# Tails interleaved with the next group's tiles, routers by group, and causal attention in head pairs

### Which function is being tuned?

```python
def _layernorm(x, axis=-1, eps=1e-05):
    m = jnp.mean(x, axis=axis, keepdims=True)
    v = jnp.var(x, axis=axis, keepdims=True)
    return (x - m) / jnp.sqrt(v + eps)
...
    # L0_ffn
    h = jax.nn.gelu(jnp.einsum('lne,he->lnh', x, proj1) + proj1_bias, approximate=False)
    out = jnp.einsum('lnh,eh->lne', h, proj2) + proj2_bias
...
    # L1_ffn, E = 8 experts; the first NL = 2 have low-rank additions to gate, up and down
    mid = jax.nn.silu(gate) * up
    out = jnp.einsum('ebtf,efd->ebtd', mid, Wd)
    out = out.at[:NL].add(jnp.einsum('ebtf,efr,erd->ebtd', mid[:NL], Da, Db))
    return jnp.einsum('bte,ebtd->btd', weights, out)
...
    # L2_ffn, weights quantised to -1, 0, 1
    hidden = jax.nn.sigmoid(x1) * x2
    return _bitlinear(hidden, w3)
...
    # L3_attn, 16 heads of 16 features in 4 groups, 16 sequences of 128 tokens
    scores = jnp.einsum('bqgsd,bkgd->bgsqk', q, k) * scale
    causal = jnp.arange(n)[:, None] < jnp.arange(n)[None, :]
    scores = jnp.where(causal, -jnp.inf, scores)
    attn = jax.nn.softmax(scores, axis=-1)
    ctx = jnp.einsum('bgsqk,bkgd->bqgsd', attn, v)
    return ctx @ Wo + bo
...
    # L3_ffn, 16 experts and a shared one
    topk_w, topk_ids = jax.lax.top_k(routing_weights, TOP_K)
    acc = acc + (h @ w2_e.T).astype(jnp.float32) * coef[:, None]
    out = shared + sparse_out.astype(x.dtype)
```

### What does the change do?

The tail's steps become separate calls. In the Gelu, ternary and both expert stages they are placed among the tiles of the next group, the transposes go to other banks than y, and loops over groups are written out. VectorE adds Gelu's bias. In the ternary stage ScalarE makes the rounded halves that VectorE made. The routers work on one group at a time, for the groups after the first among the tiles of the group before, and VectorE makes the mask of owners from the identity. The zone stage begins with the tiles of the experts without low-rank additions. The coefficient's product is a step of its own in one bank. Causal attention takes two head groups at a time: their score products alternate, their weighted sums are cut in halves that alternate, and there are six buffers of probabilities in place of three. No two stages of the list follow each other here, so no tail crosses a stage's end.

```diff
+    def dve_take(self, dve, g, n, bias=None):
+
+        c, nc = self.core, self.core.nc
+        self.x_rows_ready(dve, g, n - g)
+        for h in range(2):
+            last = nc.vector.tensor_tensor(
+                c.xs[:, 2 * h:2 * h + 2, :], c.bank[6 + h][:, :].rearrange("p (i d) -> p i d", i=2),
+                c.x[:, g * GB + 2 * h:g * GB + 2 * h + 2, :], ALU.add)
+        last.then_inc(self.y_free, 1)
+        if bias is not None:
+            link = Chain(dve, self.chain_dve)
+            dve.wait_ge(self.y_free, n + 2)
+            for h in range(2):
+                last = nc.vector.tensor_tensor(c.xs[:, 2 * h:2 * h + 2, :], c.xs[:, 2 * h:2 * h + 2, :],
+                                               bias.unsqueeze(1).to_broadcast([P, 2, D]), ALU.add)
+            link.after(last)
+            link.restart()
+        dve.sem_inc(self.y_ready, 1)
...
+    def pe_turn(self, pe, n, k, bank):
+
+        c, nc = self.core, self.core.nc
+        pe.wait_ge(self.xn_ready, n + 1)
+        for i in range(GB):
+            last = nc.tensor.transpose(bank[:, i * P:(i + 1) * P], c.xn[:, i, k * P:(k + 1) * P],
+                                       c.ident[:, :])
+        last.then_inc(self.xps_ready, 1)
+
...
-            def group(g, ahead):
-                tail.pe_may_write(pe, g + n0)
-                for q in range(2):
-                    nc.tensor.matmul(c.bank[6 + q][:, :], c.ones[0:1, :], b2[0:1, :],
-                                     start=True, stop=False, skip_group_check=True)
-                for j in range(HC):
-                    if j + 2 < HC:
-                        up(g, j + 2)
-                    pe.wait_ge(h_ready, g * HC + j + 3)
-                    c.alone(pe)
-                    for i in range(GB):
-                        last = nc.tensor.matmul(tail.y_bank(i), h[:, j % 2, i * P:(i + 1) * P],
-                                                w2[:, j, :], start=False, stop=j == HC - 1,
-                                                skip_group_check=True)
-                    last.then_inc(h_used, 1)
-                pe.wait_ge(h_used, g * HC + HC + 2)
-                pe.sem_inc(tail.y_ready, 1)
-                if ahead is not None:
-                    up(ahead, 0)
-                    up(ahead, 1)
-                tail.pe(pe, g + n0)
...
+            for q in range(ALL):
+                g, j = divmod(q, HC)
+                if q + 2 < ALL:
+                    up(q + 2)
+                pe.wait_ge(h_ready, q + 3)
+                if j == 0:
+                    tail.pe_may_write(pe, n0 + g)
+                for i in range(GB):
+                    last = nc.tensor.matmul(tail.y_bank(i), h[:, q % 2, i * P:(i + 1) * P], w2[:, j, :],
+                                            start=j == 0 and i % 2 == 0, stop=j == HC - 1,
+                                            skip_group_check=True)
+                last.then_inc(h_used, 1)
+                if j in (3, 4) and tail.late(g):
+                    tail.pe_half_copied(pe, n0 + g - 2, j - 3)
+                    tail.pe_turn(pe, n0 + g - 1, j - 3, turned[j - 3])
...
+def make_owners(nc, dve, link, ident, pick, who, E, widths):
+
+    rows = 3 * QUAD
+    link.after(nc.vector.tensor_tensor(pick, ident[0:rows, 0:QUAD], ident[0:rows, QUAD:2 * QUAD], ALU.add))
+    link.after(nc.vector.tensor_tensor(pick, pick, ident[0:rows, 2 * QUAD:rows], ALU.add))
+    at = e = 0
+    for experts, width in widths:
+        units = who[:, at:at + experts * width].rearrange("p (e i) -> p e i", e=experts)
+        last = nc.vector.tensor_copy(units, pick[:, e:e + experts].unsqueeze(2).to_broadcast(
+            [rows, experts, width]))
+        at, e = at + experts * width, e + experts
+    return last
...
+            tail.pe_x_ready(pe, 0, n0)
+            router.pe_begin(pe)
+            router.pe_logits(pe, 0)
+            pe.wait_ge(weights.loaded, weights.count)
+            up(0)
+            up(1)
+            router.pe_turn(pe, 0)
+            coefficients(0)
+            for q in range(ALL):
+                g, j = divmod(q, J)
+                if q + 2 < ALL:
+                    up(q + 2)
+                pe.wait_ge(h_ready, q + 3)
+                if q + 1 < ALL:
+                    coefficients(q + 1)
+                if j == 0:
+                    tail.pe_may_write(pe, n0 + g)
+                for i in range(GB):
+                    last = nc.tensor.matmul(tail.y_bank(i), h[:, q % 2, i * P:(i + 1) * P], wd[:, (j + first) % J, :],
+                                            start=j == 0 and i % 2 == 0, stop=j == J - 1, skip_group_check=True)
+                last.then_inc(h_used, 1)
+                if j in (3, 4) and tail.late(g):
+                    if j == 3 and g > 0:
+                        router.pe_copied(pe, g)
+                    tail.pe_half_copied(pe, n0 + g - 1, j - 4)
+                    tail.pe_turn(pe, n0 + g - 1, j - 3, turned)
+                if j == 5 and g + 1 < NG:
+                    tail.pe_half_copied(pe, n0 + g - 1, 1)
+                    tail.pe_x_ready(pe, g + 1, n0)
+                    router.pe_logits(pe, g + 1)
+                if j == 11 and g + 1 < NG:
+                    router.pe_turn(pe, g + 1)
...
+            router.dve_begin(dve)
+            router.dve_first(dve, 0)
+            router.dve_second(dve, 0)
+            router.dve_third(dve, 0)
+            router.dve_adapt(dve)
+            for q in range(ALL):
+                g, j = divmod(q, J)
+                dve.wait_ge(a_ready, q + 1)
+                dve.wait_ge(h_used, q + 1)
+                nc.vector.tensor_tensor(au[:, q % 2, :], a[:, q % 2, :], c.bank[2 + q % 2][:, :], ALU.mult)\
+                    .then_inc(au_ready, 1)
+                dve.wait_ge(au_ready, q + 1)
+                dve.wait_ge(c_ready, q + 1)
+                nc.vector.tensor_tensor(h[:, q % 2, :], au[:, q % 2, :], c.bank[4][:, :], ALU.mult)\
+                    .then_inc(h_ready, 1)
+                if j == 0 and g > 0:
+                    dve.wait_ge(h_used, g * J + 2)
+                    tail.dve_take(dve, g - 1, n0 + g - 1)
+                if tail.late(g):
+                    if j == 1:
+                        tail.dve_stats(dve, n0 + g - 1)
+                    if j == 2:
+                        tail.dve_norm(dve, n0 + g - 1)
+                if g + 1 < NG:
+                    if j == 6:
+                        router.dve_first(dve, g + 1)
+                    if j == 8:
+                        router.dve_second(dve, g + 1)
+                    if j == 9:
+                        router.dve_third(dve, g + 1)
...
-            nc.gpsimd.memset(who, 0.0).then_inc(who_made, 1)
-            pool.wait_ge(who_made, 1)
-            n = 1
-            for q in range(3):
...
-                nc.gpsimd.affine_select(out=rows, in_=rows, pattern=[[1, HID]], compare_op=ALU.is_ge,
-                                        fill=0.0, base=0, channel_multiplier=-I).then_inc(who_made, 1)
...
+            for q in range(ALL + 1):
+                g, j = divmod(q, J)
+                if q < ALL:
+                    act.wait_ge(s["gu_ready"], q + 1)
+                    if q >= 2:
+                        act.wait_ge(s["m_ready"], q - 1)
+                    nc.scalar.activation(a[:, q % 2, :], c.bank[q % 2][:, :], ACT.Sigmoid)\
+                        .then_inc(s["a_ready"], 1)
+                if q >= 1:
+                    act.wait_ge(s["m_ready"], q)
+                    act.wait_ge(s["h_used"], q)
+                    nc.scalar.activation(hh[:, (q - 1) % 2, :], h[:, (q - 1) % 2, :], ACT.Copy)\
+                        .then_inc(s["hh_ready"], 1)
+                if j == 1 and g + 1 < NG:
+                    round_tokens(g + 1)
...
-                    link.after(nc.vector.tensor_tensor(h[:, j % 2, :], a[:, j % 2, :],
-                                                       c.bank[2 + j % 2][:, :], ALU.mult))
-                    dve.wait_ge(s["h_used"], g * J + j + 1)
-                    link.after(nc.vector.tensor_copy(hh[:, j % 2, :], h[:, j % 2, :]))
-                    nc.vector.tensor_tensor(hl[:, j % 2, :], h[:, j % 2, :], hh[:, j % 2, :].bitcast(F32),
-                                            ALU.subtract).then_inc(s["h_ready"], 1)
...
-            def scores(g, u):
-                i, kv = u // KV, u % KV
-                tok, at = slice(i * P, (i + 1) * P), slice(kv * QUAD, kv * QUAD + HD)
-                bank = c.bank[SCORES[u % 3]]
-                pe.wait_ge(s["p_ready"], g * U + u + 1)
+            def scores(g, v):
+                pair = (2 * v, 2 * v + 1)
+                pe.wait_ge(s["p_ready"], g * U + 2 * v + 2)
                 c.alone(pe)
-                nc.tensor.matmul(bank[:, :], ident16, future16, start=True, stop=False,
-                                 skip_group_check=True)
+                for u in pair:
+                    nc.tensor.matmul(c.bank[SCORES[u % 3]][:, :], ident16, future16, start=True, stop=False,
```

(178 more changed lines are left out.)

872 lines of the change are left out of this document (483 added, 389 removed).

### What does the profiler show before the change?

How to read it: one execution, slowest core, us unless ns; L and a number is a source line. 1 busy time by engine, 2 the same in 40 slices (tenths; PEclk the granted TensorE clock), 3 DMA queues, 4 the chain that set the end, 5 groups by cost and what they waited for, 6 DMA issues and landing times. The chain is left out here.

```text
span 4907.8 us, 49606 instructions
## 1 busy us (share of the span) xinstructions
PE 3928.6 (80%) x15142; PEld 2394.6 (49%) x15158; DVE 2699.6 (55%) x5843; ACT 1556.7 (32%) x3930; POOL 216.7 (4%) x254
## 2 busy tenths in 40 slices
PE   7660866664998989989789965678688888699998
PEld 4440522222665656656545533344544445355555
DVE  4559158886776767767633257677634422322222
ACT  3321123223554545545311122366133310111111
POOL 0000000001000000000100000000000000200000
PEclk8875877776999999999989987788877877799999
DMA  1000010000000000000100000000000020000000
GB/s 50 0 17 0 8 69 0 0 0 35 1 1 1 1 1 1 1 1 35 39 0 0 0 18 0 20 0 1 11 14 0 0 90 0 0 0 0 0 0 17
DMA packets 9743, 53.31 MB, mean 11 GB/s; under 512 B 4165, under 2 KB 4566, under 8 KB 7130
## 3 DMA queue, kind: packets, MB, share of 16 engines
q1 hardware_dynamic: 9418, 48.97, 2.6%
q10 hardware_dynamic: 144, 2.10, 0.1%
HBM read 48.97 MB, written 2.10 MB: 10 GB/s over the span
## 5 line engine op out<-in xcount | busy, mean ns | idle before, releaser
L475 PE MATMUL bank<-x_cols,arena 128*128 (+1 forms) x1408 | 636.4, 595 | 12.9 <-ACT x_cols L269 8.3
L543 DVE TENSOR_TENSOR arena<-arena,bank 128x512 f32<-128x512 f32 x176 | 121.2, 689 | 672.5 <-PE bank L491 645.8
L475 PEld LDWEIGHTS bank<-x_cols,arena 128*128 128x128 f32 x1408 | 267.1, 191 | 282.7 <-issue 270.0
L2801 PE MATMUL bank<-arena 128*128 128x512 f32 x768 | 365.5, 598 | 49.4 <-DVE arena L3105 26.9
L514 ACT ACTIVATE arena<-bank 128x512 f32<-128x512 f32 x176 | 105.3, 598 | 844.2 <-PE bank L479 844.2
L491 PE MATMUL bank<-arena 128*128 128x256 f32 x1408 | 331.4, 379 | 0.0
L491 PEld LDWEIGHTS bank<-arena 128*128 128x128 f32 x1408 | 266.4, 190 | 88.5 <-issue 55.5
L1240 PE MATMUL bank<-arena,ident 128*128 128x512 f32 x256 | 168.1, 790 | 137.3 <-DVE arena L1390 137.3
L2870 PE MATMUL bank<-arena,xs 128*128 128x256 f32 x1024 | 245.1, 381 | 3.9 <-DVE xs L3075 3.9
L2973 ACT ACTIVATE arena<-bank,arena 128x128 f32<-128x128 f32 x512 | 181.3, 367 | 195.3 <-DVE arena L3135 195.3
L2811 PE MATMUL bank<-arena 128*128 128x512 f32 x384 | 202.9, 610 | 45.9 <-ACT arena L2962 35.5
(11 more groups left out here) (434 smaller groups left out, 7538.8 us busy)
## 6 DMA issues: line engine op xcount, KB each, us to landing
arena<-in_L1x_wproj SPq DMA_DIRECT2D x1, 4096.0 KB, 13.3
arena<-in_L_wg SPq DMA_DIRECT2D x1, 3584.0 KB
arena<-in_L_wu SPq DMA_DIRECT2D x1, 3584.0 KB
arena<-in_L_wd SPq DMA_DIRECT2D x1, 3584.0 KB
arena<-in_L_w SPq DMA_DIRECT2D x3, 768.0 KB
arena<-in_ctx ACTq DMA_DIRECT2D x1, 2048.0 KB, 12.5
x_rows<-in_x SPq DMA_DIRECT2D x1, 2048.0 KB, 12.2
arena<-in_L_ffn_proj SPq DMA_DIRECT2D x2, 1024.0 KB
```

Of the source, the lines that this page charges most:

```text
L475: last = nc.tensor.matmul(c.bank[bank + j % 2][:, :], weight[:, k, lo:lo + P], c.xT[:, k, bass.ds(g * GT, GT)], start=k == 0, stop=k == DC ...
L543: link.after(nc.vector.tensor_tensor(au[:, j % 2, :], a[:, j % 2, :], c.bank[2 + j % 2][:, :], ALU.mult))
L2801: last = nc.tensor.matmul(c.bank[m % 2][:, :], w[:, k, :], src[:, k, :], start=k == 0, stop=k == DC - 1)
```

### How fast was the old version?

| what | us |
| --- | --- |
| median of 3 runs (lowest, highest) | 4917.38 (4911.37, 4922.49) |
| profiled execution, its own time | 4909.58 |
| its span in the profile | 4907.8 |
| TensorE busy in the span | 3928.6 (80%) |
| VectorE busy | 2699.6 (55%) |
| ScalarE busy | 1556.7 (32%) |
| GpSimd busy | 216.7 (4%) |
| Gelu stage, 500.9 to 660.5 | 159.6 |
| zone expert stage, 2437.4 to 2851.4 | 414.0 |
| ternary stage, 3436.0 to 3559.1 | 123.1 |
| causal attention, 3559.1 to 3944.5 | 385.4 |
| top-4 expert stage, 4237.8 to 4907.8 | 670.0 |

### What happened to the run time?

Faster: a run takes 2.9% less time than it did.

The changed kernel takes 4774.05 us (median; 4771.2 to 4775.41) where the kernel before takes 4916.6 us: 142.6 us less, ratio 0.9709, 95% interval 0.9692 to 0.9726. The profiled execution took 4775.41 us, its span is 4773.7 us.

A forecast was written before the change was run, and what follows sets the result against it. The program was taken as one chain of stages, so each stage's saving comes off the end: -28, -24, -18, -22 and -76 sum to -168 us, 4917 to about 4749 us, 8 times in 10 between 4690 and 4805.

The forecast's parts named there:

- Causal attention, forecast -76 us: Causal attention: pairs share the array and hide the slow output copy; groups go from 92 to about 73 us, 19 x 4.
- roughly 30: Causal attention: projection, drain and tail, in us per group, added to VectorE's 39 us to make about 73 us.
- Ternary, forecast -24 us: Ternary stage: TensorE needs 18 us and VectorE 17 of 27 per group; with hand-overs 21 us, saving 6 x 4.
- Gelu, forecast -28 us: Gelu stage: with the tail among the next group's tiles, 39 us per group falls to 31 plus a little, 7 x 4.
- Zone experts, forecast -18 us: Zone stage: only the first group's router ahead saves some 24 us; router work and small stalls in three groups return 6.
- Top-4 experts, forecast -22 us: Top-4 stage: a shorter prelude saves some 29 us; router work and small stalls inside three groups give back 7.
- The strongest way to a slower end: Expert stages: router waits lower TensorE's clock; two or three half-speed groups return over 178 us, about 4930 us; slower 0.04.

### Why was the prediction right in sum and wrong in one stage?

The time fell from 4916.6 to 4774.05 us, 142.6 us (ratio 0.9709, 0.9692 to 0.9726); the forecast was 4749 us, within 4690 to 4805. The main cause is causal attention, whose stage went from 385.4 to 294.9 us. With its new form alone in the old kernel the stage took 294.1 us, and the kernel 4823.2 us.

The errors of the stages went both ways: ternary came out 42.5 us and zone 8.6 us worse than forecast, causal attention 14.5, top-4 5 and Gelu 4.3 us better. That the sum came within 25 us is in part luck.

- **Causal attention, forecast -76 us, measured -90.5.** The forecast named two mechanisms: pairs of head groups share the array, and pairs give the slow output copy more time to hide. Both places gave time, but hiding the copy did not take pairs. In the old kernel ScalarE copied the output of four head groups only after the next exponentials. TensorE's next weighted sum stood still for the copy, 2.32 us, and then took 1.88 us at a granted clock of 0.50, the lower level of 1.2 GHz, instead of 1.05 us; the projection behind it took 2.77 us, and 1.99 with the copy moved. Rows of the kernel before (scores and weighted sum of one head group, then the copy, the sum that waited and the projection):

```profile
3603.77 1.15 PE L1852 MATMUL bank<-arena 16*128 16x128 f32 x8
...
3605.44 1.05 PE L1871 MATMUL bank<-arena 128*32 128x512 f32 x2
...
3610.04 0.61 ACT L1937 ACTIVATE arena<-bank 128x512 f32<-128x512 f32 x1
...
3610.80 1.88 PE L1871 MATMUL bank<-arena 128*32 128x512 f32 x2 [2.32 <-ACT arena L1937]
...
3612.61 2.77 PE L1879 MATMUL bank<-arena 128*128 128x256 f32 x8
```

  Moving that copy ahead of the exponentials, and nothing else, took the old stage to 332.4 us: 53.0 us. The changed kernel has the copy ahead of a pair's exponentials too; whether pairs alone would have hidden it was not tried.

  In the changed kernel with both head groups' scores taken from one strip of rows, so that they no longer share the array, the stage took 328.5 us: 33.6 us more than the changed kernel's 294.9. Between 332.4 and 328.5 lie pairs, six buffers and shared weighted sums, and all of it brings 3.9 us, though TensorE's weighted sums fall from 18.3 to 9.3 us per group of tokens, 36 us in four. A wait that came with the pairs takes much of this back, and the granted clock is lower, 0.83 instead of 0.88. TensorE opens a pair's scores with a product of the mask (L2071) that waits for exponentials, 7.7 us per group in the changed kernel and 6.6 with scores from one strip; with one head group at a time and the copy moved it (L1849) waits for nothing, as the first two of these lines show, and the last two are the changed kernel's:

```profile
L1849 PE MATMUL bank<-arena 128*128 128x512 bf16 x12 | 5.3, 444 | 0.0
L1871 PE MATMUL bank<-arena 128*32 128x512 f32 x32 | 18.3, 661 | 0.0
```

```profile
L2071 PE MATMUL bank<-arena 128*128 128x512 bf16 x12 | 5.4, 516 | 9.7 <-ACT arena L2158 7.7 <-ACT arena L2149 1.7 <-issue 0.3
...
L2199 DVE TENSOR_REDUCE arena<-bank 128x4 f32<-128x512 f32 x16 | 10.3, 687 | 18.4 <-PE bank L2077 18.2
```

  By the code the second head group of a pair takes the score bank that the first of the pair before held, as there are three; no run tried a fourth.

  That -76 us came near is luck: the forecast kept VectorE's 39 us and added "roughly 30" that no row gives, and the two make 69 us, not the 73 it wrote (by 69 the saving would have been 92 us). VectorE does not set a group's length: it waits 18.2 us per group for scores (L2199), and when TensorE's scores took 9.6 us more, the group took 8.4 us more.

  The scores' sharing is what the Trainium skill's page "TensorEngine Tiling (Array Packing)" states under "Key Properties", that tiles in different places of the array work in parallel; the trace agrees, 1.16 us for a pair's 16 instructions in two strips of rows against 2.05 us in one.
- **Ternary, forecast -24 us, measured +18.5: the step that failed.** The forecast counted each engine's work (18 us TensorE, 17 us VectorE per group) and allowed 21 us for the hand-overs, but did not follow the order in each engine's queue. A tile is kept as a rounded half, which ScalarE now makes, and the rest, which VectorE makes. ScalarE and VectorE take the new tile's sigmoid and product before the older tile's rounding and rest, and the next up product waits for that rest: 4.14 us per tile instead of 2.88. ScalarE also stood waiting for a tail's transposes with a ready sigmoid behind them. With the older tile first the stage went from 144.3 to 117.2 us, with the column copies one tile later to 127.5, with both to 104.6. So with both the new form does bring nearly what was forecast here (21.2 us against the stage before); the order and the copies' place took it away. How much of the 21.2 us is the tail among tiles and how much the rounding on ScalarE was not separated.
- **Gelu, forecast -28 us, measured -32.3.** The mechanism held: the waits for the tail are gone, TensorE is busy 28.0 of 28.0 us and its clock went from 0.87 to 1.00. A group takes 28.4 us from tail to tail, where the forecast had 32: the bias, which TensorE added in 3.8 us per group, went to VectorE and was not counted. No run separates it.
- **Zone experts, forecast -18 us, measured -9.4.** The forecast put 24 us on a start with only the first group's router ahead; the first down product came 16.7 us earlier. TensorE waits for VectorE's sums of the low-rank additions before any up product (2438.4 us), then comes to the router's transposes only behind the up products of two tiles (2448.4 us), and then waits 2.97 us for a tile's product on VectorE. From the first down product on the stage grew by 7.3 us (350.3 to 357.5; 6 were forecast). In three groups the next group's router stands among the tiles: its logits are 1.85 us of TensorE, and its short operations hold VectorE, so that once per group TensorE waits 2.5 us:

```profile
2690.48 0.19 DVE L1183 TENSOR_TENSOR arena<-arena 128x32 f32<-128x32 f32 x1 [1.32 <-ACT arena L1120]
...
2696.51 0.69 DVE L673 TENSOR_TENSOR arena<-arena,bank 128x512 f32<-128x512 f32 x1
...
2697.98 3.70 PE L586 MATMUL bank<-x_cols,arena 128*128 128x512 f32 x8 [2.51 <-DVE arena L677]
```

  The chain of the router (L1183 and on) runs from 2690.5 us, and the expert tile's product (L673) comes only at 2696.5.
- **Top-4 experts, forecast -22 us, measured -27.** Forecast were 29 us at the start less 7 in the groups. The first down product came 25.7 us earlier, and the groups did not pay: 153.8 us instead of 154.1. TensorE was busy 152.15 of 154.0 us in a group before and 153.8 of 153.8 after: the waits that went, for the tail, made room for the router's work. What part of the 25.7 us is the router of one group instead of four, and what part the mask of owners that VectorE now makes, no run takes apart. But the mask cost more than its own time: in the kernel before, four of the router's last six casts on VectorE took 2.5 to 3.2 us (one of 128x272 elements stands below, and an operation on two tensors of that size that took 0.43 us), and each of the four ended within 0.2 us of the end of one of GpSimd's mask writes. That GpSimd's writes held them up is read from these times and was not tried by a run.

```profile
4263.20 3.12 POOL L601 MEMSET arena<- 17x3584 bf16 x1
...
4263.68 2.80 DVE L444 CAST arena<-arena 128x272 bf16<-128x272 f32 x1
...
4269.64 0.43 DVE L447 TENSOR_TENSOR arena<-arena 128x272 f32<-128x272 f32 x1
```

- **The clock.** The strongest way to a slower end that the forecast named, router waits that let the clock fall, did not come: TensorE's granted clock in the zone and top-4 groups stood at 1.00.

### What carries over to other kernels?

When a tile passes through several engines in turn, follow one tile through every queue in program order, not only the sum of each engine's work: an engine that begins the new tile before it finishes the old one puts work of the new tile into the older one's way (here a ternary tile took 4.14 us instead of 2.88), and a copy that waits in a queue blocks ready work behind it. Issue a short copy that frees a bank ahead of longer work in the same queue: in the old causal attention that one move was worth 53 us. When products are made to share the array, look for what waits next: halving the weighted sums' time brought little, as the pairs then waited for exponentials. A router moved out of a prelude costs what its chain of short operations delays in the main loop, 2.5 us per group in the zone stage and nothing in top-4; look for the tile that stands behind it.

### What did the runs show of the hardware that was not expected?

- Two head groups' weighted sums, 32 output columns each in different strips, shared the array without alternating: 1.05 us for a pair as two products of 512 columns one after the other, 1.06 us in alternating halves, and 1.05 us for one head group alone.
- Scores from two strips of 16 rows took 1.16 us a pair when they alternated, 1.71 us one head group after the other, and 2.05 us from one strip.
- The first stage's last copy started anywhere from 347.6 to 357.9 us in executions whose first stage was the same code but for its tail; what sets this was not tried.
